# Attention and routed experts on one core: deeper rings in the expert stage and a rearranged seam before it

### Which function is being tuned?

```python
B, S, DM, H, DH = 32, 256, 512, 16, 32          # batches, rows, width, heads
def reference(x, ctx, mask_rows, mask, Wq, Wk, Wv, Wo, tile_sigs, W, b):
    q, k, v = layernorm(x) @ Wq.T, ctx @ Wk.T, ctx @ Wv.T        # in 16 heads of 32
    scores = where(mask_rows & mask, q @ k.T / sqrt(32), -inf)
    x = x + (nan_to_0(softmax(scores)) @ v) @ Wo.T
    idx = argmax(make_pe(256, 32) @ sign(tile_sigs).T, axis=-1)   # expert by position
    y = layernorm(x)
    return x + y @ W[idx].T + b[idx]                              # 8 experts, 512 x 512
```

### Which lines change?

- Expert stage: the product of block j goes to one of six PSUM banks (two of `pA`, four halves of `pS`) and `y2` has six buffers in place of three; the split rows have three buffers in place of two. VectorE adds block j-3 after it has transposed block j+1 and made the low part of block j. The positions of a block are read before the wait ahead of its DMAs.
- Seam: all eight experts are loaded by ScalarE's queue (six after tile 59, two after tile 61), none after the last rows. To this end the attention weights lie in another order. The splits are shared anew; GpSimd's last one is gone.
- The last tile's rows are scaled by VectorE (subtract the mean, multiply) in place of ScalarE, and the quarters are stored ahead of the biased rows, with a semaphore of their own, on which the quarter loads wait.
- After the last attention product TensorE does 64 products of `ones` with `ident`, 128 columns each, whose result nobody reads.

```diff
+        X2 = 3
+        WARM = 64
-        FIRST_FREE, LATER_FREE, LAST_FREE = (0, 1, 2, 4, 5), (6, 7), (3,)
+        FIRST_FREE, LATER_FREE = (0, 1, 4, 5, 2, 3), (6, 7)
-        HIGH_ORDER = (0, 1, 2, 4, 5, 6, 7, 3)
+        HIGH_ORDER = (0, 1, 4, 5, 2, 6, 7, 3)
...
@@ short_sync @@
             def store_y(t):
+                if t < h.tiles - 1:
+                    sp.wait_ge(y_normal_ready, t + 1)
+                else:
+                    sp.wait_ge(last_y_normal_ready, 1)
+                store_quarters(sp, t // 2, t % 2, t % 2)
                 sp.wait_ge(y_biased_ready, t + 1)
-                sp.wait_ge(y_normal_ready, t + 1)
-                store_rows(sp, slice(t * P, (t + 1) * P), t // 2, t % 2, t % 2)
+                store_rows(sp, slice(t * P, (t + 1) * P), t % 2)
...
                 store_y(h.tiles - 2)
                 store_y(h.tiles - 1)
-                load_expert_set(sp, LAST_FREE)
-                for b in range(2):
-                    sp.wait_ge(y_stored[b], 32 * h.tiles // 2)
...
@@ short_gpsimd @@
+            def last_y_rstd(t):
+                y, m = y_sb[:, t % 2, :], h.y_mom[:, t % 2, :]
+                pool.wait_ge(y_mom_ready, t + 1)
+                pool.tensor_scalar(m[:, 1:2], m[:, 1:2], EPS, None, ALU.add).then_inc(last_y_var_ready, 1)
+                pool.wait_ge(last_y_var_ready, 1)
+                pool.tensor_tensor(y[:, DM + 1:DM + 2], m[:, 1:2], neg_half[:], ALU.pow).then_inc(last_y_ready, 1)
...
-                expert_low(pool, 1, 0, 0)
-                expert_low(pool, 1, 1, 1).then_inc(wf_lo_pool, 1)
                 y_rstd(h.tiles - 2)
                 add_bias(h.tiles - 2)
-                y_rstd(h.tiles - 1)
+                last_y_rstd(h.tiles - 1)
                 add_bias(h.tiles - 1)
...
@@ short_scalar @@
+                    if t == h.tiles - 3:
+                        expert_high(act, 0)
                     if t == h.tiles - 2:
-                        expert_high(act, 0)
-                    if t == h.tiles - 1:
-                        expert_high(act, 2)
+                        expert_high(act, 4)
...
                     ot_high(t)
+                    if t == h.tiles - 3:
+                        expert_high(act, 1)
...
-                    if t == h.tiles - 2:
-                        expert_high(act, 1)
+                    if t == h.tiles - 5:
+                        act.wait_ge(kt_done, h.groups)
+                        act.wait_ge(q_done, KC * h.groups)
+                        act.wait_ge(v_done, h.groups)
+                        load_expert_set(act, FIRST_FREE)
+                    if t == h.tiles - 3:
+                        act.wait_ge(s_done, h.tiles)
+                        act.wait_ge(s_drained, h.tiles)
+                        load_expert_set(act, LATER_FREE)
+                expert_high(act, 5)
                 y_normalise(h.tiles - 2)
-                expert_high(act, 4)
-                y_normalise(h.tiles - 1)
-                for t in (5, 6, 7, 3):
-                    expert_high(act, t)
+                act.wait_ge(op_done, h.tiles)
+                expert_high(act, 2)
...
@@ short_vector @@
+            def last_y_normalise(t):
+                y, m = y_sb[:, t % 2, :], h.y_mom[:, t % 2, :]
+                dve.wait_ge(last_y_ready, 1)
+                wait(dve, quarters_stored[t % 2], 16 * (t // 2))
+                dve.tensor_scalar(y_normal[:, t % 2, :], y[:, 0:DM], m[:, 0:1], y[:, DM + 1:DM + 2], ALU.subtract, ALU.mult)\
+                    .then_inc(last_y_normal_ready, 1)
...
-                expert_low(dve, 1, 2, 3).then_inc(wf_lo_dve, 1)
+                    if t == h.tiles - 2:
+                        expert_low(dve, 1, 0, 1)
+                expert_low(dve, 1, 2, 3)
                 residual(h.tiles - 1)
                 y_moments(h.tiles - 1)
-                dve.wait_ge(y_ready, h.tiles)
-                expert_low(dve, 2).then_inc(wf_lo_dve, 1)
+                last_y_normalise(h.tiles - 1)
+                expert_low(dve, 4)
+                expert_low(dve, 5)
...
@@ short_tensor @@
                 project_o(h.tiles - 1)
+                for n in range(WARM):
+                    pe.matmul(pT[:, 0, 0:P], ones[:], ident[:], start=True, stop=True)
...
@@ experts @@
+        def product_bank(r):
+            return pA[:, r, :] if r < 2 else pS[:, (r - 2) // 2, (r % 2) * 512:(r % 2) * 512 + 512]
...
         def experts_sync(sp):
             sp.wait_ge(positions_known, 1)
+            at = positions(sp, 0)
+            for b in range(2):
+                sp.wait_ge(quarters_stored[b], 16 * SHORT.tiles // 2)
             for j in range(NR):
-                gather_quarters(sp, j, range(PB))
+                gather_quarters(sp, j, at)
+                if j + 1 < NR:
+                    at = positions(sp, j + 1)
...
+            expert_high(act, 6)
             for j in range(NR):
                 high(j)
+                if j < 2:
+                    expert_high(act, (7, 3)[j])
...
-            dve.wait_ge(wf_lo_pool, 2)
-            dve.wait_ge(wf_lo_dve, 2)
-            dve.sem_inc(wf_lo_ready, 3)
-            expert_low(dve, 4)
-            expert_low(dve, 5)
+            dve.wait_ge(wf_lo_pool, 1)
+            expert_low(dve, 2).then_inc(wf_lo_ready, 3)
             transpose(0)
-            transpose(1)
-            expert_low(dve, 6)
-            low(0)
-            for j in range(NR):
+            for j in range(NR + X2):
                 if j + 1 < NR:
-                    low(j + 1)
-                if j + 2 < NR:
-                    transpose(j + 2)
-                if j == 0:
-                    expert_low(dve, 7)
+                    transpose(j + 1)
+                if j == X2:
                     expert_low(dve, 3).then_inc(wf_lo_ready, NE - 3)
-                finish(j)
+                if j < NR:
+                    low(j)
+                if 1 <= j <= 2:
+                    expert_low(dve, 5 + j)
+                if j >= X2:
+                    finish(j - X2)
...
@@ product of block j @@
-                wait(pe, y2_ready, j - 1)
+                wait(pe, y2_ready, j + 1 - R)
```

More of the change, by code:

```diff
@@ L176, in kernel_program @@
         late_raw.close()
[L177 to L180, removed]
-        attn_stack = ExitStack()
-        w_hi = {n: sb(f"w{n}_hi", [P, KC, DM], F32R, attn_stack) for n in "qkv"}
-        w_lo = {n: sb(f"w{n}_lo", [P, KC, DM], F32R, attn_stack) for n in "qkv"}
+        row_stack = ExitStack()
+        y_sb = sb("y", [P, 2, DM + 2], F32, row_stack)
+        y_biased = sb("y_biased", [P, 2, DM], F32, row_stack)
+        y_normal = sb("y_normal", [P, 2, DM], F32, row_stack)
+        sb("rest_of_late_raw", [P, 2 * DM], F32, row_stack)
+        attn_stack = ExitStack()
+        w_hi, w_lo = {}, {}
+        w_hi["q"] = sb("wq_hi", [P, KC, DM], F32R, attn_stack)
+        w_hi["k"] = sb("wk_hi", [P, KC, DM], F32R, attn_stack)
+        w_hi["v"] = sb("wv_hi", [P, KC, DM], F32R, attn_stack)
+        w_lo["q"] = sb("wq_lo", [P, KC, DM], F32R, attn_stack)
+        w_lo["o"] = sb("wo_lo", [P, KC, DM], F32R, attn_stack)
+        w_lo["k"] = sb("wk_lo", [P, KC, DM], F32R, attn_stack)
         w_hi["o"] = sb("wo_hi", [P, KC, DM], F32R, attn_stack)
-        w_lo["o"] = sb("wo_lo", [P, KC, DM], F32R, attn_stack)
+        w_lo["v"] = sb("wv_lo", [P, KC, DM], F32R, attn_stack)
         FULL = f = Form(1, NBLKS)
@@ L282, in kernel_program @@
         attn_stack.close()
+        row_stack.close()
+        X2 = 3
+        WARM = 64
+        x2_hi = sb("x2_hi", [P, X2, DM], F32R)
+        x2_lo = sb("x2_lo", [P, X2, DM], F32R)
+        sb("rest_of_rows", [P, 2 + 2 + 2 * DM])
         wf_hl = sb("wf_hl", [P, NE, 2 * KC * DM], F32R)
-        FIRST_FREE, LATER_FREE, LAST_FREE = (0, 1, 2, 4, 5), (6, 7), (3,)
+        FIRST_FREE, LATER_FREE = (0, 1, 4, 5, 2, 3), (6, 7)
         wf_loaded = [sem(f"wf_loaded_{t}") for t in range(NE)]
         wf_hi_ready = sem("wf_hi_ready")
-        HIGH_ORDER = (0, 1, 2, 4, 5, 6, 7, 3)
+        HIGH_ORDER = (0, 1, 4, 5, 2, 6, 7, 3)
         wf_lo_pool = sem("wf_lo_pool")
-        wf_lo_dve = sem("wf_lo_dve")
         wf_lo_ready = sem("wf_lo_ready")
@@ L296, in part_of, with load_expert @@
             return wf_hl[:, t, n * KC * DM:(n + 1) * KC * DM]
-        def load_expert(sp, t):
-            sp.dma_start(part_of(t, 1).bitcast(F32).rearrange("p (c n) -> p c n", c=KC),
+        def load_expert(eng, t):
+            eng.dma_start(part_of(t, 1).bitcast(F32).rearrange("p (c n) -> p c n", c=KC),
                          wf[t].rearrange("(c p) n -> p c n", p=P)).then_inc(wf_loaded[t], 16)
@@ L373, in kernel_program @@
         y_stored = [sem(f"y_stored_{b}") for b in range(2)]
+        quarters_stored = [sem(f"quarters_stored_{b}") for b in range(2)]
         xt_loaded = sem("xt_loaded")
@@ L381, in kernel_program @@
         added = sem("added")
-        all_zeroed = sem("all_zeroed")
         all_x_loaded = x_loaded[2 * SHORT.c - 2:]
@@ L412, in kernel_program, with load_expert_set @@
```

(86 more changed lines are left out.)

12 lines of the change are left out of this document (4 added, 8 removed).

### Where does the old version spend its time?

How to read it: one execution, slowest core, us unless ns; L and a number is a source line. 1 busy time by engine, 2 the same in 40 slices (tenths; PEclk the granted TensorE clock), 3 DMA queues, 4 the chain that set the end, 5 groups by cost and what they waited for, 6 DMA issues and landing times.

```text
span 918.5 us, 16909 instructions
## 1 busy us (share of the span) xinstructions
PE 869.1 (95%) x5416; PEld 698.8 (76%) x5417; DVE 725.4 (79%) x1028; ACT 432.0 (47%) x761; POOL 639.6 (70%) x833
## 2 busy tenths in 40 slices
PE   5999999999999999999999999999972799999997
PEld 4777888878888788887888788887851588888885
DVE  5999888787878888787888888787985777777774
ACT  5645555555555555554656455554546122222221
POOL 3688678685768667595768667685567477777774
PEclk9999999999999999999999999999997799999999
DMA  9512432433242432424242533423188699999992
GB/s 340 200 36 60 137 118 81 130 100 129 70 130 87 144 113 85 128 92 141 69 128 78 155 95 103 128 84 91 63 289 262 201 286 291 288 283 289 291 293 78
DMA packets 123123, 141.59 MB, mean 154 GB/s; under 512 B 16128, under 2 KB 89376, under 8 KB 120992
## 3 DMA queue, kind: packets, MB, share of 16 engines
q1 hardware_dynamic: 111296, 104.69, 36.5%
q0 software_dynamic: 11360, 35.66, 12.1%
q10 hardware_dynamic: 384, 0.21, 0.1%
HBM read 90.18 MB, written 51.90 MB: 155 GB/s over the span
## 4 chain that ended last, share of the span: by engine, by line
PE 86%; DVE 7%; POOL 2%; issue 2%; DMA 1%; SPq 1%; ACT 0%; DVEq 0%; POOLq 0%
PE pS L1429 27%; PE pA L1710 20%; PE pA L1429 19%; PE pS L1487 7%; PE pA L1510 6%; PE pT L1498 5%; PE pS L1455 1%; POOL wf_hl L310 1%; DVE s L1281 1%; DVE row L1277 1%; DVE s L1272 1%; DVE row L1287 1%; DVE wf_hl L310 1%; POOL y_biased L1045 0%; DMA xq<-x_scratch 0%
## 5 line engine op out<-in xcount | busy, mean ns | idle before, releaser
L1710 PE MATMUL pA<-wf_hl,x_hi 128*128 x560 | 141.4, 396 | 21.3 <-ACT x_hi L1651 18.9
L1272 DVE TENSOR_TENSOR s<-pS,bias 128x1024 f32<-128x1024 f32 x64 | 77.9, 1218 | 82.9 <-PE pS L1487 82.1
L1710 PEld LDWEIGHTS pA<-wf_hl,x_hi 128*128 128x128 f32 x560 | 106.8, 191 | 44.5 <-issue 22.3
L1060 POOL TENSOR_TENSOR s<-s,row 128x1024 f32<-128x1024 f32 x64 | 121.8, 1902 | 2.3 <-DVE row L1292 2.3
L1176 ACT CAST ot_hi<-pA 128x512 fp32r<-128x512 f32 x64 | 37.6, 588 | 178.1 <-PE pA L1510 177.9
L1036 POOL TENSOR_SCALAR y_mom<-y_mom 128x1 f32<-128x1 f32 x64 | 13.8, 216 | 149.3 <-DVE y_mom L1312 147.9
L1651 ACT CAST x_hi<-x2t 128x512 fp32r<-128x512 f32 x70 | 43.5, 621 | 151.2 <-PE pA L1710 143.0
L1429 PE MATMUL pA<-wo_hi,ot_hi 128*128 128x512 f32 x256 | 108.7, 425 | 5.9 <-DVE ot_lo L1296 5.9
L1429 PE MATMUL pS<-xt_hi,wq_hi 128*128 128x512 f32 x256 | 104.4, 408 | 2.3 <-DVE wq_lo L1332 2.3
L1632 POOL DMA_INDIRECT out_dram<-y,scatter_rows x70 | 79.8, 1140 | 37.7 <-issue 19.2
L1281 DVE SCALAR_TENSOR_TENSOR s<-row,s 128x1024 f32<-128x1024 f32 x64 | 102.5, 1602 | 2.2
(11 more groups left out here) (126 smaller groups left out, 1919.3 us busy)
## 6 DMA issues: line engine op xcount, KB each, us to landing
xq<-x_scratch SPq DMA_DIRECT2D x280, 64.0 KB
xt_raw<-in_x_t SPq DMA_DIRECT2D x16, 1024.0 KB, 6.5
x<-in_x SPq DMA_DIRECT2D x64, 256.0 KB, 3.4
y_scratch<-y_biased SPq DMA_DIRECT2D x64, 256.0 KB, 2.1
x_scratch<-y_normal SPq DMA_DIRECT2D x64, 256.0 KB, 2.8
wf_hl<-in_wf SPq DMA_DIRECT2D x8, 1024.0 KB, 9.4
ctx_raw<-in_ctx_t SPq DMA_DIRECT2D x32, 128.0 KB, 2.9
mask_early<-in_mask SPq DMA_DIRECT2D x1, 1536.0 KB, 11.3
```

What stands on the lines that cost most here:

```text
L1060: pool.tensor_tensor(p, p, h.row[:, t % h.c, 3, :].unsqueeze(2).broadcast_to([P, H, BK]), ALU.mult)\
L1272: dve.tensor_tensor(h.s_sb[:, t % h.c, :].rearrange("p (h k) -> p h k", h=H), pS[:, 0, :].rearrange("p (h k) -> p h k", h=H), h.bias[:, t ...
L1710: return pe.matmul(pA[:, r % 2, :], rows[:, r % 2, c * P:(c + 1) * P], w, start=first, stop=last)
```

### How long did it take before?

| stretch, us | TensorE busy | VectorE busy | ScalarE busy | GpSimd busy | granted clock | DMA share |
|---|---|---|---|---|---|---|
| 680 to 695 | 12.34 | 7.93 | 10.85 | 12.84 | 0.89 | 0.72 |
| 695 to 717 | 3.07 | 12.63 | 11.86 | 13.06 | 0.65 | 0.82 |
| 722.5 to 730 | 5.15 | 5.75 | 0.97 | 4.07 | 0.77 | 0.46 |
| 760 to 800 | 40.00 | 29.62 | 8.92 | 31.07 | 1.00 | 0.94 |

### What was expected?

TensorE was taken to bound both stages, with the time to be won at the seam between them. From 919.3 us, 9 us gained and 0.5 us lost to weight loads gave 910.8 us, range 907.5 to 914.5.

### What happened to the run time?

The kernel now needs 0.68% more time.

The kernel takes 925.47 us (median of 9 runs, 922.20 to 927.52) against 919.05 us before (10 runs, 917.46 to 920.05). The ratio is 1.0068, with a 95% interval of 1.0054 to 1.0081: 0.7% slower. The profiled execution took 925.58 us; its span is 923.8 us, 5.3 us more than before.

What follows compares the result with a forecast made beforehand.

Steps and rivals of the forecast that it cites:

- The change leaves the twelve products per block as they are: Expert stage: TensorE takes 2.72 us for each of 70 blocks at full clock, its twelve products unchanged, so almost no gain.
- Block 4 starts near 723 instead of 732, 9 us gained at the seam: Between attention and experts: once VectorE has block 3's low part near 722, TensorE starts block 4 9 us sooner.
- The last store 2.4 us earlier: Before the experts: without GpSimd's 3.5 us of weight splitting and one ScalarE copy, the last rows' store comes 2.4 us earlier.
- 0.5 us off for the loads: ScalarE's six weight loads, part of them slack, cost 0.5 us of the gain; five had kept SyncE's queue for 5.13 us.
- The quarters 2 us faster, block 0 transposed near 707.5: Before the first expert product: quarter loads issue another 0.8 us earlier and land 2 us faster; TensorE could start near 709.
- The idle products: After attention: 64 products take some 14 us, end near 710.5, hold the clock and cost the start about 1.5 us.
- VectorE's three splits ahead of block 3's low part: First expert blocks: VectorE, with transposes and three splits of 2.2 us, is the limit; block 3's low part comes near 722.
- The end, one sum and one scatter, stays: Kernel's end: what follows the last product, one sum and one scatter, was claimed unchanged.
- The strongest way to the other side: Seam: clock falls before the idle products, they take 28 us, first block starts near 724, kernel takes 921 us; slower 0.06.

### Why was the prediction wrong?

**The main cause of the measured slowdown is the address of one buffer: 5.2 of 6.4 us.** The change moved the split rows to a place that starts at a multiple of 64 bytes, while the expert weights start 32 bytes above one. Every product of the expert stage then came 233 instead of 227 ns after the one before, a block took 2.80 instead of 2.72 us, and from block 5 on that cost 65 * 0.08 = 5.2 us. With 32 bytes left free ahead of the split rows and nothing else altered, the changed kernel took 920.25 instead of 925.47 us. With the split rows of the kernel before shifted by 32 bytes, off the weights' offset, it went from 919.05 to 924.85 us. With the weights moved down instead, so that both start at a multiple of 64, a block took 2.72 us again. Against the forecast of 910.8 us the kernel missed by 14.7 us: 5.2 by the address, and some 9.5 because the gain before the expert stage did not come.

**"The change leaves the twelve products per block as they are": this step failed, and it made most of the slowdown.** Their number, shape and clock did stay; their time did not. The kernel before already had a sign of it: products with the output weights 233 ns apart, all others of that shape 227, at the same clock. The Trainium skill, "TensorE: Matmul & The Clock Gate", section "Wait — 56ns, not 53.3ns?", puts back-to-back products of 512 columns at full clock 215.7 ns apart. The trace does not agree for these fp32r products, each with a weight load of its own: 227 ns with operands that agree modulo 64, 233 with operands that don't.

**"Block 4 starts near 723 instead of 732, 9 us gained at the seam" (the stretch between attention and experts): this step failed too.** It started at 730.67, and block 5 was 0.15 us ahead of before. The aligned kernel, which is the changed one with its split rows moved by those 32 bytes, is still 0.13% slower than before (interval 0.01 to 0.24%), so by the medians the seam gave nothing. In the one execution of it that was traced TensorE was 3.0 us ahead of before from block 5 to its last product, a third of the 9 us, and 1.8 us of them were left at the last scatter. The terms of the 9 us, one by one:

- *The last store 2.4 us earlier* (GpSimd's split taken away): it came 0.3 us later, at 702.48. From VectorE's last add in attention to that store the path did get shorter, 4.7 us instead of 5.8, but the add itself came 1.3 us later (697.74 against 696.41). Six weight loads held ScalarE's queue from 660.64 to 669.87 us, the copies for tile 60 waited 7.19 us, and the adds of tiles 59 and 60 were 12.1 us apart, not 8.7. GpSimd came to the rows of tile 60 2.4 us later than before (687.22 against 684.79), its split of expert 0 behind them took 5.97 us instead of 5.03, and the last add waited 1.97 us for what GpSimd did next. The prediction took 0.5 us off for the loads, by five loads in 5.13 us on SyncE in the trace before; six take 9.2. With the loads issued by SyncE the adds were 8.7 us apart again, but the kernel only went to 924.84 us: now the stores stood behind the loads, one of them landed 10.51 us after its issue, and GpSimd, which waited 2.38 us for it, came to tile 60's rows at 687.50. The Trainium skill, "DMA: Bandwidth & Descriptors", section "Issuing engines are not separate DMA queues", says that DMAs from any engine run on the same 16 DMA engines, and that spreading them saves only time on the issuing sequencer, usually small beside the transfer. The traces agree that the sequencer's time is what changed hands, six loads took 9.2 us to issue on ScalarE and 9.05 on SyncE, but here it was not small.
- *The quarters 2 us faster, block 0 transposed near 707.5*: it was 710.89. The first load was issued at 705.11, 1.4 us earlier than before, but two of the first eight issues took 1.93 and 1.60 us where 0.33 is usual. Block 1 was transposed at 715.24, no earlier than the 715.05 of before. In the aligned kernel without the idle products no quarter load issued ahead of 720 us was held like that.
- *The idle products*: 14 us was forecast and 14.45 measured. The granted clock stayed at 1.00 through them and up to 730 us, but TensorE then needed 3.16 us before the first real product, which was not in the sum; and with the three splits put off, eight products right behind them took 3.78 us, at half clock, so they did not hold it in every execution. Without them the aligned kernel took 919.39 instead of 920.25 us.
- *VectorE's three splits ahead of block 3's low part*: right in kind, TensorE stood 2.52 us there; but the low part came at 728.61 and not near 722, since the transposes before it were late. The granted clock was then 0.50 between 730.0 and 733.4 us and cost block 4 about 1.2 us (3.27 instead of 2.03 us for eight products). With the three splits put off the stop was gone, but block 3 ended no sooner.

**"The end, one sum and one scatter, stays": right for the changed kernel, not for the aligned one.** The prediction had no term for GpSimd, which issues one gather and one scatter per block. In the traced execution of the aligned kernel two scatters were left after the last sum, not one. The order of VectorE's work had moved GpSimd's start: VectorE adds block 0 only behind the low part of block 3, and so behind all three splits, and the first scatter was issued at 730.16 in the changed kernel and 728.86 in the aligned one, against 725.02 before; with the splits put off it was 725.05. And GpSimd makes up little of a delay. With the splits put off it was behind, and went from the scatter of block 20 to that of block 60 in 108.3 us, 2.71 us each, where TensorE takes 2.72. Four scatters were left when TensorE ended, the last was issued at 914.50, 4.9 us after TensorE's last product, and the kernel took 922.42 us. It had fallen behind between blocks 10 and 20, where two scatters beside VectorE's splits took 2.67 and 3.11 us instead of 1.02. How much of a larger head start of TensorE would have reached the end was not measured.

The length of GpSimd's issues by itself does not show how full its queue is, as it follows the pace of the block. The first two rows are of the kernel before, where one gather and one scatter take 0.97 + 0.30 + 1.14 + 0.30 = 2.71 us, a block of TensorE; the last two are of the changed kernel, where the same two take 0.97 + 0.30 + 1.22 + 0.30 = 2.79 us, again a block. The shortest pairs take 2.60 us.

```profile
789.33 0.97 POOL L1626 DMA_INDIRECT yg<-y_scratch,gather_rows  x1 [0.30 <-issue]
790.61 1.14 POOL L1632 DMA_INDIRECT out_dram<-y,scatter_rows  x1 [0.30 <-issue]
```

```profile
894.31 0.97 POOL L1665 DMA_INDIRECT yg<-y_scratch,gather_rows  x1 [0.30 <-issue]
895.59 1.22 POOL L1671 DMA_INDIRECT out_dram<-y,scatter_rows  x1 [0.30 <-issue]
```

**The strongest way to the other side** was named as idle products at half clock, 28 us long, for 921 us. They ran at full clock (14.45 us); the slowdown came from elsewhere.

Open: what the 1.2 us are that the aligned kernel is still slower than the one before; why single issues of SyncE were held, which is tied to the idle products only by three long ones ahead of 720 us in each of the five traces with them and none in the three without; and whether the loss of 6.5 ns a product depends on other offsets than 0 and 32 bytes, which wasn't tried.

### What carries over to other kernels?

When a change moves an operand of TensorE, work out the start addresses of both operands modulo 64 before and after; a shift of 32 bytes was worth 0.6% here, more than half of what the whole seam was meant to give. Compare the step from product to product between stages at the same clock: two products of the same shape that differ by some ns are a sign. Before time is won ahead of a long loop, see how fast each other queue in the loop runs when it is behind, and not only how long its issues look: here GpSimd then took 2.71 us per block against TensorE's 2.72, so a late start of it is hardly made up. And where work is moved out of a stop, look at what it lands beside: three splits put off from the seam into the loop removed the stop and made the kernel 2.2 us slower by the medians.

### What was not expected of the hardware?

- A 128x128 by 128x512 fp32r product at full clock takes 227 ns when both operands start at the same distance (0 or 32 bytes) from a multiple of 64, and 233 ns when they differ, in either direction; seen in the expert stages of all eight kernels (three that differ, five that agree) and in attention's output products.
- Weight loads of 1 MB issued back to back: the first took 0.39 us to issue, the last three together 7.70 us. On ScalarE that time is taken from its computing: the copies after them began 7.19 us late.
- After 128 idle matrix instructions TensorE's first real product came 3.01 to 3.39 us after the last of them (five kernels), with its rows' high part ready 2.1 us before in the changed kernel. What it waited for is not shown.
- Two scatters of GpSimd that ran beside a VectorE split of 2.28 us took 2.67 and 3.11 us, where an undisturbed one takes 1.02; neither needed the result of the split.
